# Summing residual and bias in DRAM, and starting the first local block 12 units sooner, in a post-norm attention kernel on eight cores

## The chip, the cores and the metric

The kernel runs as one program on the 8 cores of one Trainium2 chip; each core has its own sequence of the batch and shares no data with the others. A core has TensorE (PE, matmuls, with weight loads PEld), VectorE (DVE), ScalarE (ACT), GpSimd (POOL) and SyncE (SP), which here only issues transfers. Sixteen DMA engines of the core serve the transfers that SP issues (the hardware queue, q1) and those that POOL issues (the software queue, q0; every transfer that casts or accumulates goes there). The metric is the device time of the slowest core in microseconds. Shown before: a median of 2079.31 us over 3 runs (2078.56 to 2081.32).

## The reference

Each core gets x of 2048 tokens by 1024 features. The first layer is dense causal attention with 16 heads and a distance-dependent factor on the scores, then a residual sum and a layer norm. The second is a two-layer stack of local attention (windows of 512) and a gated feed-forward, then the last norm.

```
# layer 0
x = layernorm(x + attn(x, Wq, Wk, Wv, Wo, bo, rel_emb))
#   attn: scores = (q . k) * rel_emb[clip(|i-j|, 0, 16)], causal softmax, ctx @ Wo + bo
x = layernorm(x + ffn_stack(x, ...))
#   ffn_stack, for l in range(2):
#     h = shift_token(x); q, k, v = h @ wqkv[l]; l2norm, rotary, local attention
#     x = x + o @ wo[l]
#     h = layernorm(shift_token(x)); a, g = split(h @ w1[l] + b1[l])
#     x = x + (a * gelu(g)) @ w2[l] + b2[l]
```

What the change touches is the first line: `x + ctx @ Wo + bo`, its norm, and the first of the eight local blocks (512 tokens of one of the two local layers) that reads the result.

## The kernel before

**The order of work.** `timeline()` puts every task on one axis of positions and sorts them; each engine's program walks the sorted list `TIMELINE` and emits what it has to do for a task. So positions set only the order on each engine. When something runs is decided by semaphores and by what stands ahead of it in the same engine's program.

**Dense stage.** Heads go in 8 pairs. A pair has 36 units (`UNITS`), over 4 rows of 512 queries (`qt` 0 to 3, with 3, 7, 11 and 15 units): a unit is a block of keys against a row, with scores on PE ("U", L635), the near-diagonal factor on VectorE (L956), the exponential on ScalarE (L1194), a triangular mask on POOL (L1415, L1419) and the context on PE ("X", L654). `D0` is the position of unit 0; below, positions are told in units from `D0`. While the units of pair p run, PE also projects queries and keys of pair p+1 ("DQ", "DK", L593), woven between them. Its weights wqk[p+1] are loaded by POOL (L1372, "DW") one phase of 36 units before the first projection that uses them. Between all this POOL issues 82 casting copies of later weights from DRAM to DRAM ("PC": wlB from wlH, L1437; wfB from wfH, L1440), one each 3 units, up to unit 253.

**Residual and bias.** SP loads the rows of x ("LDA", L1565 to L1573, first half after pair 3, and "LDS", L1618, for the last four chunks of 128 rows) into SBUF, and POOL adds the bias rows boH to each chunk there by an accumulating transfer ("AB", L1432): chunks 0 to 5 at units 174 to 214, the other ten after the dense stage. The first of them waits on POOL for the load of x.

**Output and first norm.** "OP" (L721) is half of an output projection of one 128-row chunk: 8 matmuls; 32 of these. VectorE adds the result to the chunk (L1041, L1043), takes statistics (L1051, L1054), and ScalarE applies the norm (L1271 and others); SP stores the chunk to x1spill (L1626). The first 6 chunks stand in the last dense units, the other ten (20 projections) in the first local block, four of them at its end.

**First local block.** Turned tiles of the normed rows ("TH", L741), values ("V", L757), eight projections of queries and keys ("QK", L768), each with a rotation and a norm ("NR", L776 and L780, with VectorE and POOL between them), scores ("S", L796), contexts ("AV", L814), output ("WO", L829), a shifted copy by SP ("XS", L1682 to L1691), statistics and a second norm on VectorE (L1125, L1137), turned again ("TN", L741), and then the feed-forward (L858, L879). Its weights come by "LDW" on SP (L1647) after the last context of pair 6, three ahead and five as buffers come free. The following seven blocks run beside the feed-forward of the block before.

Of the kernel before, what the change touches and what calls it, by code (L numbers as in the profile page):

```python
# [142 lines left out]
class Sig:  # L143
# [113 lines left out]
NG = 8 * NU  # L257
D0 = -400
ROW_GAP = 3.0
FIRST_LOCAL = D0 + 7 * NU + 21.3  # L260
# [17 lines left out]
def timeline():  # L278
# [23 lines left out]
    for n in range(NG):  # L302
        u = UNITS[n % NU]
# [12 lines left out]
    for p in range(1, 8):  # L316
# [7 lines left out]
        span = weight[NU * (p - 1):NU * (p - 1) + 33]  # L324
        filled = [sum(span[0:j]) / sum(span) for j in range(34)]
        for i, entry in enumerate(items):
            if entry:
                (kind, a, b), part = entry
                share = i / len(items)
                j = max(j for j in range(33) if filled[j] <= share)  # L330
# [12 lines left out]
    for ch in range(12):  # L343
        put(D0 + 4 * NU + 30 + 8 * ch if ch < 6 else start + 28.3 + 0.6 * (ch - 6), "AB", 0, ch)
    for j in range(4):
        put(start + 25, "LDS", 0, 12 + j)
        put(start + 34.3 + 0.6 * j, "AB", 0, 12 + j)
    for ch in range(16):
        for dh in range(2):
            g = 2 * ch + dh  # L350
            if ch < 4:
                at = D0 + 7 * NU + 9.5 + 1.0 * g
            elif ch < 6:
                at = D0 + 7 * NU + 22 + 2 * (g - 8)
            else:
                at = start + 33 + g - 12
            put(at, "OP", 0, ch, dh)
        put(at + 0.2, "L1S", 0, ch)
        put(at + 1.5, "L1R", 0, ch)
        put(at + 2.3, "L1N", 0, ch)  # L360
        put(at + 3.0, "L1A", 0, ch)
        put(at + 4.2, "L1O", 0, ch)
    put(start - 3, "ONES", 0)
    put(start + 57.2, "LDB", 0)
    put(3 * PHASE + 2, "LDB", 4)
    for n in range(8):
        base = PHASE * (n - 1) if n else FIRST_LOCAL
        early = base - PHASE if n else D0 + 7 * NU + 4
# [3 lines left out]
        for j, at in ((3, 11.5), (4, 11.6), (5, 13.5), (6, 15.5), (7, 17.5)):  # L372
            put(base + at - (6.5 if n else 0), "LDW", n, j)
        put(base - 8 if n else D0 + 7 * NU + 1, "TRIG", n)
        if n == 0:
            put(base, "COL", n)
            for d in range(8):
                put(base + 0.3 + d, "TH", n, d)
        else:
            put(FIRST_LOCAL + (0, 48, 56.5)[n] if n < 3 else 6 if n == 3 else base - 2 * PHASE + 24, "CB", n)  # L380
            for i in range(4):
                put(FIRST_LOCAL + 58 + 0.1 * i if n == 1 else base - 48 + 5 * i, "TD", n, i)
            base -= 6.5
        for i in range(4):
            put(base + 8.3 + i, "V", n, i)
        for j in range(8):
            put(base + 12.3 + j, "QK", n, j)
            put(base + 14.8 + j, "NR", n, j)
            put(base + 16.6 + j, "QN", n, j)
# [8 lines left out]
        for i in range(4):  # L398
# [5 lines left out]
            put(base + 57.9 + 0.1 * i, "B2", n, i)  # L404
# [6 lines left out]
    for n in range(8):  # L411
        base = PHASE * n
        for s, u in enumerate(FSLOTS):
            put(base + s - 9 if n or s >= 10 else FIRST_LOCAL + 53.4 + 0.1 * s, "LDF", n, s)
# [28 lines left out]
EARLY_OUT = 12  # L443

# [174 lines left out]
def tensor_scores(k, e, v, n):  # L619
    p, u = n // NU, UNITS[n % NU]  # L620
    s = k.ps[n % 2]
    if n % NU == 0:
# [18 lines left out]
def tensor_context(k, e, v, n):  # L641
    p, u = n // NU, UNITS[n % NU]
    if n % (4 * NU) == 0:
        e.wait_ge(*k.s.dones.at(p // 4))
        e.wait_ge(*k.s.freed_v.at(number("DV", p // 4, 15)))
    if u.first and n > 0:
        e.wait_ge(*k.s.norm.at(p if u.qt else p - 1, u.qt - 1 if u.qt else 3, 1))
# [55 lines left out]
def out_bank(k, t):  # L703
    i = 2 * t.i + t.j
    return k.gbank(BANK_NO[t]) if i < EARLY_OUT else k.bank(i % 4 // 2, i % 2)


def tensor_out(k, e, v, t):
# [7 lines left out]
    elif i < EARLY_OUT + 4:  # L716
        e.wait_ge(*k.s.prob.at(NG - 1))
    else:
        e.wait_ge(*k.s.opr.at(i - 4))
# [118 lines left out]
def tensor_ffn_in(k, e, v, n, s, u, part):  # L838
    if part == 0:
# [3 lines left out]
        if u.k >= 20 or (u.kind == "g" and u.k == 1):  # L843
            if n == 0:
                e.wait_ge(*k.s.opr.at(28 + in_bank(u)))
# [102 lines left out]
def vector_near(k, e, v, n):  # L948
    u = UNITS[n % NU]
# [10 lines left out]
def vector_dense_context(k, e, v, n, step):  # L960
    if step == 0:
        return
    p, qt = n // NU, UNITS[n % NU].qt
# [831 lines left out]
```

## Time and profile before

| | |
|---|---|
| median of 3 runs | 2079.31 us (2078.56 to 2081.32) |
| profiled execution | 2085.1 us |
| spans of its cores | 2072.0 to 2083.6 us, slowest core 3 |
| mean granted clock of the cores | 0.962 to 0.967 |
| busy in the span of core 3 | PE 1852.9 us (89%), ACT 996.6 (48%), DVE 895.7 (43%), POOL 584.8 (28%) |
| chain of waits that ended last, by engine | PE 69%, ACT 10%, issue 7%, DVE 6%, DMA 3% |
| DMA, share of 16 engines over the span | hardware queue 39.0%, software queue 28.7% |

How to read it: the chain and the busy time say that PE is the bound over the whole span. Where PE is thin is seen in stretches of time, and why is seen in the lists of waits, of which each line gives the waiting engine and its line, what released it, the total, the count and the longest. A transfer's "landing" is the time from its issue to its last byte.

### The profile page before, as it was taken

How to read it: one execution, taken by the hardware profiler on the slowest of the kernel's cores; microseconds unless marked ns; L12 is line 12 of the kernel's file. 1: busy time of each engine (PE TensorE's matmuls, PEld its weight loads, DVE VectorE, ACT ScalarE, POOL GpSimd, SP SyncE). 2: the span in 40 equal slices, each digit the busy share in tenths (PEclk: the TensorE clock that was granted, in tenths of full speed). 3: DMA queues.
4: the chain of work that ended last, by engine and by line, in shares of the span. 5: the costliest groups of instructions: out<-in, count | busy, mean ns of one | idle time of the engine just before them, and what ended most of it. 6: DMA issues, size and time to landing. Idle time of an engine off the chain costs nothing.

```text
span 2083.6 us, 29950 instructions; the slowest of 8 cores (2072.0 to 2083.6 us)
## 1 busy us (share of the span) xinstructions
PE 1852.9 (89%) x9112; PEld 777.1 (37%) x9112; DVE 895.7 (43%) x1488; ACT 996.6 (48%) x1191; POOL 584.8 (28%) x617
## 2 busy tenths in 40 slices
PE   6899998487977589999999999999999999999996
PEld 2333332122322233443443344344344344434442
DVE  2444433243455534515435343552544533545322
ACT  0477777388653237327525623723633561472310
POOL 4334333343133033124214312221312422331100
PEclk9999999798897899999999999999999999999998
DMA  9389999999647874454765766677568456634752
GB/s 132 61 112 104 110 127 133 130 135 124 121 132 182 198 186 117 140 194 138 174 195 155 171 190 181 151 210 225 144 173 235 139 157 195 204 97 129 207 153 98
DMA packets 148348, 320.79 MB, mean 154 GB/s; under 512 B 45442, under 2 KB 50306, under 8 KB 145252
## 3 DMA queue, kind: packets, MB, share of 16 engines
q1 hardware_dynamic: 134724, 239.56, 39.0%
q0 software_dynamic: 13472, 79.31, 28.7%
q8 instruction: 82, 1.34, 0.3%
q14 instruction: 70, 0.57, 0.1%
HBM read 340.43 MB, written 74.98 MB: 199 GB/s over the span
## 4 chain that ended last, share of the span: by engine, by line
PE 69%; ACT 10%; issue 7%; DVE 6%; DMA 3%; another core or an unknown queue 2%; SPq 1%; POOL 1%; ACTq 0%; DVEq 0%; POOLq 0%
PE PS L858 21%; PE PS L879 15%; PE PS L654 6%; PE PS L768 5%; PE PS L593 4%; PE PS L635 3%; PE PS L814 3%; PE PS L829 2%; PE PS L757 2%; PE PS L589 2%; ACT M L1194 2%; PE PS L796 2%; ACT M L1203 2%; PE PS L741 1%
## 5 line engine op out<-in xcount | busy, mean ns | idle before, releaser
L858 PE MATMUL PS<-M 128*128 128x512 bf16 (+1 forms) x2752 | 653.0, 382 | 4.0 <-ACT M L1344 2.2
L858 PEld LDWEIGHTS PS<-M 128*128 128x128 bf16 (+1 forms) x2752 | 260.5, 99 | 316.7 <-issue 40.0
L1194 ACT ACTIVATE M<-PS,DS 128x1024 bf16<-128x1024 f32 (+1 forms) x288 | 297.3, 1064 | 134.7 <-DVE PS L956 74.6
L879 PE MATMUL PS<-M 128*128 128x512 bf16 (+1 forms) x1408 | 331.9, 380 | 0.0
L1146 DVE SCALAR_TENSOR_TENSOR M<-PS,COL,M 128x512 bf16<-128x512 f32 (+1 forms) x176 | 130.5, 748 | 269.6 <-PE PS L858 145.8
L1529 POOL TENSOR_TENSOR M<-M,MSK 128x256 bf16<-128x256 bf16 (+1 forms) x152 | 141.1, 928 | 327.4 <-ACT M L1312 327.4
L1312 ACT ACTIVATE M<-PS,LMX 128x1024 bf16<-128x1024 f32 (+3 forms) x152 | 158.8, 1045 | 141.1 <-PE PS L796 135.4
L879 PEld LDWEIGHTS PS<-M 128*128 128x128 bf16 (+1 forms) x1408 | 137.2, 98 | 168.9 <-issue 28.2
L654 PE MATMUL PS<-M 128*128 128x512 bf16 (+3 forms) x640 | 169.0, 368 | 32.8 <-POOL M L1415 30.3
L593 PE MATMUL PS<-M 128*128 128x512 bf16 x512 | 144.8, 393 | 24.9 <-DMA M<-xB 19.3
L1513 POOL TENSOR_TENSOR M<-M 128x512 bf16<-128x512 bf16 x64 | 70.6, 1103 | 326.4 <-DVE M L1066 260.2
L635 PE MATMUL PS<-M 64*128 64x512 bf16 (+7 forms) x880 | 113.8, 310 | 45.5 <-ACT M L1194 44.5
L1344 ACT ACTIVATE M<-PS,COL 128x512 f32<-128x512 f32 (+1 forms) x176 | 114.0, 684 | 83.3 <-PE PS L858 82.1
L1540 POOL TENSOR_TENSOR M<-M 128x1024 f32<-128x1024 f32 x32 | 74.2, 2348 | 273.0 <-DVE M L1137 240.4
L768 PE MATMUL PS<-M 128*128 128x512 bf16 x512 | 122.5, 382 | 16.4 <-DVE M L1077 14.7
L1162 DVE TENSOR_TENSOR M<-M,PS 128x512 f32<-128x512 f32 x64 | 41.8, 689 | 187.1 <-PE PS L879 187.1
L956 DVE TENSOR_TENSOR PS<-PS,GNT 128x288 f32<-128x288 f32 (+1 forms) x96 | 53.0, 553 | 125.7 <-PE PS L635 125.2
L1066 DVE CAST M<-PS 128x512 bf16<-128x512 f32 x64 | 44.3, 692 | 144.7 <-PE PS L768 144.7
L635 PEld LDWEIGHTS PS<-M 64*128 64x128 bf16 x880 | 34.0, 94 | 164.0 <-issue 163.8
L1332 ACT ACTIVATE M<-PS,COL 128x512 bf16<-128x512 f32 x64 | 49.6, 778 | 90.3 <-PE PS L741 90.1
L654 PEld LDWEIGHTS PS<-M 128*128 128x128 bf16 x640 | 51.3, 100 | 106.2 <-issue 72.4
L796 PE MATMUL PS<-M 64*128 64x512 bf16 (+1 forms) x448 | 57.8, 305 | 37.1 <-ACT M L1312 37.1
(114 smaller groups left out, 2099.5 us busy)
## 6 DMA issues: line engine op xcount, KB each, us to landing
M<-wfB SPq DMA_DIRECT2D x520, 256.0 KB, 3.3
wfB<-wfH POOLq DMA_DIRECT2D x64, 512.0 KB, 27.1
M<-wlB SPq DMA_DIRECT2D x64, 512.0 KB, 5.4
wlB<-wlH POOLq DMA_DIRECT2D x16, 512.0 KB, 17.5
M<-boH POOLq DMA_DIRECT2D x16, 512.0 KB, 15.3
M<-TrigH SPq DMA_DIRECT2D x8, 1024.0 KB, 7.3
x1spill<-M SPq DMA_DIRECT2D x16, 512.0 KB, 4.2
xmid<-M SPq DMA_DIRECT2D x16, 512.0 KB, 5.6
```

The source lines that it names most:

```text
L593: mm = e.matmul(k.gbank(g), w, v.XB[:, c, 512 * t.i:512 * t.i + 512], start=c == 0, stop=c == 7)
L635: mm = e.matmul(s[:, 512 * h + lo:512 * h + hi], v.K[p % 2][rows, 128 * piece.c:128 * piece.c + 128], q[rows, at:at + hi - lo], start=True ...
L654: mm = e.matmul(k.bank(2, h)[:, piece.q:piece.q + piece.hi - piece.lo], v.V[p // 4][:, piece.c, p % 4, 64 * h:64 * h + 128], v.A[:, n % 7, ...
L768: mm = e.matmul(k.gbank(g), w[:, c, side, :], v.HT[:, c, :], start=c == 0, stop=c == 7)
L796: mm = e.matmul(k.bank(2, h)[:, part.lo:part.hi], v.KR[rows, t.i, key:key + 128], v.Q[rows, t.i, part.lo:part.hi], start=True, stop=True)
L858: mm = e.matmul(out, w[:, c, 0:rows], v.HN[n % 2][:, c, :], start=c == 0, stop=c == 7)
L879: mm = e.matmul(k.bank(i // 2, i % 2), v.MC[0:rows, kk, 128 * i:128 * i + 128], w[0:rows, kk % 2, :], start=kk == 0, stop=kk == 21)
L1146: e.scalar_tensor_tensor(v.MC[0:rows, kk, :], k.bank(in_bank(u) // 2, in_bank(u) % 2)[0:rows, :], k.COL[0:rows, n // 4, kk:kk + 1], v.G[kk ...
L1194: e.activation(v.A[:, n % 7, :, lo:512], s[:, :, lo:512], AF.Exp, bias=v.bias[p % 2][:, u.qt:u.qt + 1]).then_inc(*k.s.prob.tick(n))
L1312: e.activation(a[:, :, lo:hi], k.ps[2][:, :].rearrange("p (h t) -> p h t", h=2)[:, :, lo:hi], AF.Exp, bias=k.LMX[:, 4 + l:5 + l], scale=8. ...
L1344: e.activation(v.G[kk % 2][lo:hi, :], k.bank(in_bank(u) // 2, in_bank(u) % 2)[lo:hi, :], AF.Gelu, bias=k.COL[lo:hi, n // 4, 22 + kk:23 + k ...
L1529: e.tensor_tensor(a, a, mask, op=ALU.mult).then_inc(*k.s.smask.tick(q))
```

## The change

**Residual and bias.** A new DRAM tensor `xbo` is filled by four copies of x (2 MB each, SP, "XC", positions 12 to 36), and POOL adds the bias rows to it in DRAM by sixteen accumulating transfers at units 70 to 145. The loads of residual rows now read `xbo`; the first of them waits for all sixteen. VectorE no longer waits for bias rows in SBUF.

**Order of dense rows.** Units of pairs 6 and 7 are taken from a list: (6,3), (6,0), (6,2), (7,0), (6,1), (7,1), (7,2), (7,3) as (pair, row).

**The local block sooner.** `FIRST_LOCAL` goes from unit 273.3 to 261.2. The projections of queries and keys are 2 units apart instead of 1, the scores and what follows 11 positions later against `FIRST_LOCAL`, so that they stay about where they were. The first four chunks' output projections start at unit 252.3 (261.5 before), the late ones are spread anew, and six stand beside the second norm of the block, with the norms of the last three chunks behind it ("LAST_NORM").

```diff
+def dense_order():
+    out = [(p, u) for p in range(6) for u in UNITS]
+    for p, qt in ((6, 3), (6, 0), (6, 2), (7, 0), (6, 1), (7, 1), (7, 2), (7, 3)):
+        out += [(p, u) for u in UNITS if u.qt == qt]
+    return out
...
-FIRST_LOCAL = D0 + 7 * NU + 21.3
+LATE_STAGE = 28.6
+LAST_NORM = 76
+FIRST_LOCAL = D0 + 6 * NU + 45.2
...
-    for ch in range(12):
-        put(D0 + 4 * NU + 30 + 8 * ch if ch < 6 else start + 28.3 + 0.6 * (ch - 6), "AB", 0, ch)
...
+    for b in range(4):
+        put(D0 + 12 + 8 * b, "XC", 0, b)
+    for ch in range(16):
+        put(D0 + 70 + 5 * ch, "AB", 0, ch)
...
             if ch < 4:
-                at = D0 + 7 * NU + 9.5 + 1.0 * g
+                at = D0 + 6 * NU + 36.3 + 0.8 * g
...
         for i in range(4):
-            put(base + 8.3 + i, "V", n, i)
+            put(base + (8.3 if n else 5.5) + i, "V", n, i)
         for j in range(8):
-            put(base + 12.3 + j, "QK", n, j)
...
+            at = base + (12.3 + j if n else 9.7 + 2 * j)
+            put(at, "QK", n, j)
...
-        if t.i < 12:
-            e.wait_ge(*(k.s.ld_bo0.at(5) if t.i < 6 else k.s.ld_bo1.at(11)))
-        else:
-            e.wait_ge(*(k.s.ld_bs0, k.s.ld_bs1, k.s.ld_bs2, k.s.ld_bs3)[t.i - 12].at(t.i))
+        if t.i in (0, 4, 6, 8):
+            e.wait_ge(*x_ready(k, t.i // 4).at("b" if t.i >= 6 else "a"))
+        elif t.i >= 12:
+            e.wait_ge(*(k.s.ld_s0, k.s.ld_s1, k.s.ld_s2, k.s.ld_s3)[t.i - 12].at(t.i))
...
-def gpsimd_bias_rows(k, e, v, ch):
...
-    e.dma_start(out=x_chunk(k, v, ch), in_=k.boH, accum_op=ALU.add).then_inc(*done.tick(ch))
+def gpsimd_bias_rows(k, e, ch):
+    if ch % 4 == 0:
+        e.wait_ge(*(k.s.ld_xp0, k.s.ld_xp1, k.s.ld_xp2, k.s.ld_xp3)[ch // 4].at())
+    e.dma_start(out=k.xbo[128 * ch:128 * ch + 128, :], in_=k.boH, accum_op=ALU.add,
+                max_dma_last_dim=4096).then_inc(*k.s.ld_xc.tick(ch))
...
+def sync_residual_copy(k, e, b):
+    e.dma_start(out=k.xbo[512 * b:512 * b + 512, :], in_=k.xN[512 * b:512 * b + 512, :]
+                ).then_inc(*(k.s.ld_xp0, k.s.ld_xp1, k.s.ld_xp2, k.s.ld_xp3)[b].tick())
...
     if half == 0:
-        e.wait_ge(*k.s.ctxd.at(4 * NU - 1))
-        e.dma_start(out=k.X[0], in_=k.xN[0:512].rearrange("(i p) f -> p i f", p=128)
+        e.wait_ge(*k.s.ld_xc.at(15))
+        e.wait_ge(*k.s.ctxd.at(LAST_OF[3]))
+        e.dma_start(out=k.X[0], in_=k.xbo[0:512].rearrange("(i p) f -> p i f", p=128)
```

**Where instructions move.** First SP at the start of the program, after the change; TBL, GNT, COL, ROW and EYE are start tables, M is the large SBUF area.

```order
L1574 DMA TBL<-GC 128x16
L1576 DMA COL<-colH 128x64
L1577 DMA ROW<-rowH 128x128
L1576 DMA COL<-colH 128x64
L1577 DMA ROW<-rowH 128x128
L1578 DMA EYE<-EyeH 128x128
L1582 DMA xbo<-xN 32x16384 x4
L1590 DMA M<-xbo 128x4x1024
L1592 DMA M<-xbo 128x2x1024
```

The four copies stand directly behind the tables, with none of the later waits ahead of them; before, the row behind EYE was the load of x that waits for the end of pair 3.

Second, SP where the first local block's weights are issued, before the change:

```order
L1595 DMA M<-TrigH 128x2048
L1647 DMA M<-wlB 128x2048 x3
L1626 DMA x1spill<-M 128x1024 x6
L1647 DMA M<-wlB 128x2048 x4
L1571 DMA M<-xN 128x2x1024
```

and after it:

```order
L1622 DMA M<-TrigH 128x2048
L1653 DMA x1spill<-M 128x1024 x2
L1674 DMA M<-wlB 128x2048 x3
L1653 DMA x1spill<-M 128x1024 x2
L1674 DMA M<-wlB 128x2048 x3
L1653 DMA x1spill<-M 128x1024
L1674 DMA M<-wlB 128x2048
```

Two stores of normed chunks now stand ahead of the first three weight loads.

Third, POOL just ahead of the weights of pair 6 (the row with wqk), before the change:

```order
L1415 TENSOR_TENSOR M<-M,MSK 128x2x128
L1440 DMA wfB<-wfH 16x8192
L1419 TENSOR_TENSOR M<-M,MSK 128x2x256
L1437 DMA wlB<-wlH 16x16384
L1415 TENSOR_TENSOR M<-M,MSK 128x2x128
L1437 DMA wlB<-wlH 16x16384 x3
L1415 TENSOR_TENSOR M<-M,MSK 128x2x128
L1372 DMA M<-wqk 128x2048
```

and after it:

```order
L1459 DMA wfB<-wfH 16x8192
L1450 DMA xbo<-boH 128x1024
L1444 TENSOR_TENSOR M<-M,MSK 128x2x256
L1456 DMA wlB<-wlH 16x16384
L1450 DMA xbo<-boH 128x1024
L1440 TENSOR_TENSOR M<-M,MSK 128x2x128
L1456 DMA wlB<-wlH 16x16384 x2
L1450 DMA xbo<-boH 128x1024
L1456 DMA wlB<-wlH 16x16384
L1440 TENSOR_TENSOR M<-M,MSK 128x2x128
L1397 DMA M<-wqk 128x2048
```

Of the sixteen bias-row transfers fifteen come ahead of these weights; three of them are in these rows. The wait for the residual load is gone from POOL's queue here.

## Rows read from the trace of the kernel before

**Rows 1.** Stretches of core 3: busy by engine (instructions), clock, DMA share, GB/s.
```profile
360.00:420.00 60.00, 28.14 (x152) 9.37 (x151) 16.65 (x30) 24.66 (x30) 18.31 (x24) 0.74 0.90 125
...
600.00:640.00 40.00, 20.92 (x77) 7.39 (x76) 24.88 (x38) 16.71 (x24) 21.86 (x24) 0.74 0.65 169
...
680.00:740.00 60.00, 31.23 (x129) 15.13 (x128) 27.17 (x55) 14.26 (x23) 9.73 (x5) 0.76 0.83 212
```

**Rows 2.** Waits of PE in 0 to 520 us: total us, times, longest.
```profile
PE PS L654 <- POOL M L1415: 29.8, 6, 28.0
PE PS L593 <- DMA M<-xB: 19.3, 1, 19.3
```

**Rows 3.** Timeline of PE: start, us, instructions, idle before and releaser.
```profile
370.17 1.04 PE L593 MATMUL PS<-M 128*128 128x512 bf16 x4
399.20 1.01 PE L654 MATMUL PS<-M 128*128 128x512 bf16 x2 [27.99 <-POOL M L1415]
...
575.81 1.89 PE L757 MATMUL PS<-M 128*128 128x512 bf16 x8 [0.28 <-issue]
```

**Rows 4.** Waits of POOL in 0 to 560 us.
```profile
POOL M L1432 <- DMA M<-xN: 38.7, 1, 38.7
```

**Rows 5.** Waits of PE in 600 to 740 us.
```profile
PE PS L741 <- DVE M L1137: 14.1, 1, 14.1
...
PE PS L721 <- DVE M L1043: 7.1, 1, 7.1
PE PS L768 <- DVE M L1077: 4.6, 3, 2.7
PE PS L780 <- DVE M L1066: 3.0, 4, 0.8
```

**Rows 6.** DMA queues, 8:40 us, then 260:300 us: packets, MB, share of 16 engines.
```profile
q0 software_dynamic: 3762, 4.73, 103.3%
...
q0 software_dynamic: 448, 5.24, 100.7%
```

**Rows 7.** DMA queues in 320 to 390 us.
```profile
q0 software_dynamic: 530, 6.85, 84.2%
q1 hardware_dynamic: 530, 2.11, 13.5%
```

**Rows 8.** DMA queues, 598 to 614 us, then 632 to 646 us.
```profile
q1 hardware_dynamic: 1021, 3.97, 85.0%
...
q0 software_dynamic: 595, 2.20, 88.3%
```

**Rows 9.** Timeline of SP's queue at the start.
```profile
7.59 0.74 SPq L1559 DMA_DIRECT2D EYE<-EyeH  x1
```

**Rows 10.** Landings: xB issued 2.3, wqk 249, wqk and xN 310, wqk 399 us.
```profile
M<-xB POOLq DMA_DIRECT2D x1, 1024.0 KB, 16.8
...
M<-wqk POOLq DMA_DIRECT2D x1, 512.0 KB, 29.8
...
M<-xN SPq DMA_DIRECT2D x1, 1024.0 KB, 85.7
M<-wqk POOLq DMA_DIRECT2D x1, 512.0 KB, 31.1
...
M<-wqk POOLq DMA_DIRECT2D x1, 512.0 KB, 17.6
```

**Rows 11.** Landings: wlB issued from 508.7 us, the last wfB of 511.3 us.
```profile
M<-wlB SPq DMA_DIRECT2D x3, 512.0 KB, 41.4
...
wfB<-wfH POOLq DMA_DIRECT2D x1, 256.0 KB, 37.8
```

**Rows 12.** Timeline of POOL: weights of pairs 5 and 6, and the last copy.
```profile
249.45 0.57 POOL L1372 DMA_DIRECT2D M<-wqk  x1
...
309.94 0.58 POOL L1372 DMA_DIRECT2D M<-wqk  x1
...
511.34 0.54 POOL L1440 DMA_DIRECT2D wfB<-wfH  x1
```

More of the change, by code:

```diff
@@ L257 @@
 NG = 8 * NU
+def dense_order():
[3 more added lines that the diff above has]
+    return out
+ORDER = dense_order()
+FIRST_OF = [min(n for n in range(NG) if ORDER[n][0] == p) for p in range(8)]
+LAST_OF = [max(n for n in range(NG) if ORDER[n][0] == p) for p in range(8)]
 D0 = -400
 ROW_GAP = 3.0
-FIRST_LOCAL = D0 + 7 * NU + 21.3
+LATE_STAGE = 28.6
+LAST_NORM = 76
+FIRST_LOCAL = D0 + 6 * NU + 45.2
 def woven(p):
@@ L323, in timeline @@
                 items += [(item, part) for part in range(4 if item[0] in ("DQ", "DK", "DV") else 1)]
-        span = weight[NU * (p - 1):NU * (p - 1) + 33]
-        filled = [sum(span[0:j]) / sum(span) for j in range(34)]
+        slots = 28 if p == 7 else 33
+        span = weight[NU * (p - 1):NU * (p - 1) + slots]
+        filled = [sum(span[0:j]) / sum(span) for j in range(slots + 1)]
         for i, entry in enumerate(items):
@@ L329, in timeline @@
                 share = i / len(items)
-                j = max(j for j in range(33) if filled[j] <= share)
+                j = max(j for j in range(slots) if filled[j] <= share)
                 at = base + 0.55 + j + (share - filled[j]) / (filled[j + 1] - filled[j])
@@ L342, in timeline @@
     start = FIRST_LOCAL
-    for ch in range(12):
-        put(D0 + 4 * NU + 30 + 8 * ch if ch < 6 else start + 28.3 + 0.6 * (ch - 6), "AB", 0, ch)
-    for j in range(4):
-        put(start + 25, "LDS", 0, 12 + j)
-        put(start + 34.3 + 0.6 * j, "AB", 0, 12 + j)
+    for b in range(4):
+        put(D0 + 12 + 8 * b, "XC", 0, b)
+    for ch in range(16):
+        put(D0 + 70 + 5 * ch, "AB", 0, ch)
+    for j in range(3):
+        put(start + LATE_STAGE, "LDS", 0, 12 + j)
+    put(ended + 0.3, "LDS", 0, 15)
     for ch in range(16):
@@ L351, in timeline @@
             if ch < 4:
[L352 removed]
+                at = D0 + 6 * NU + 36.3 + 0.8 * g
             elif ch < 6:
[L354 removed]
+                at = D0 + 6 * NU + 52 + 2.5 * (g - 8)
+            elif ch < 13:
+                at = start + 40 + 1.4 * (g - 12)
             else:
[L356 removed]
+                at = start + 63 + 0.9 * (g - 26)
             put(at, "OP", 0, ch, dh)
[L358 to L362, printed above, removed]
+        if ch < 13:
+            for kind, step in (("L1S", 0.2), ("L1R", 1.5), ("L1N", 2.3), ("L1A", 3.0), ("L1O", 4.2)):
+                put(at + step, kind, 0, ch)
+        else:
+            for kind, step in (("L1S", -6.8), ("L1R", 0.2), ("L1N", 0.3), ("L1A", 0.4), ("L1O", 0.5)):
+                put(start + LAST_NORM + step + 0.2 * (ch - 13), kind, 0, ch)
     put(start - 3, "ONES", 0)
[L364 removed]
+    put(start + LAST_NORM + 2, "LDB", 0)
     put(3 * PHASE + 2, "LDB", 4)
@@ L443 @@
 EARLY_OUT = 12
+LATE_OUT = [2 * t.i + t.j for t in TIMELINE if t.kind == "OP" and 2 * t.i + t.j >= EARLY_OUT]
+OUT_NO = {i: q for q, i in enumerate(LATE_OUT)}
 def bank_order():
@@ L1580, in sync_program @@
     for t in TIMELINE:
-        if t.kind == "LDA":
+        if t.kind == "XC":
+            sync_residual_copy(k, e, t.i)
+        elif t.kind == "LDA":
             sync_residual(k, e, t.i)
@@ L1617, in sync_stage @@
         e.wait_ge(*k.s.prob.at(NG - 1))
-    e.dma_start(out=v.S3[ch - 12], in_=k.xN[128 * ch:128 * ch + 128, :]
+    e.dma_start(out=v.S3[ch - 12], in_=k.xbo[128 * ch:128 * ch + 128, :]
                 ).then_inc(*(k.s.ld_s0, k.s.ld_s1, k.s.ld_s2, k.s.ld_s3)[ch - 12].tick(ch))
@@ L1747, in build_program @@
     k.xmid = dram("xmid", [S, DM], kind="Internal")
+    k.xbo = dram("xbo", [S, DM], kind="Internal")
     k.xb = [dram(f"xb{l}", [S + 1, DM], BF16, "Internal") for l in (0, 1)]
```

75 lines of the change are left out of this document (34 added, 41 removed), and 4 rows, old and new, of the table DMA_SIGNALS.

## The prediction

> **What bounds the kernel now.** I read the spans first: the profiled execution took 2085.1 us, its slowest core (3) spanned 2083.6 us, and the median of the runs shown is 2079.3 us, so sums made on the profile come out 5.8 us above the median; 0.2% (4 us) is what a measurement can tell from no change. Then I read TensorE (PE) by stretches. After about 740 us the second half of the program is nearly solid PE work, and the change leaves it alone. Before that PE is thin in the stretch 360 to 420 us and in the passage from dense attention to the first local block, 600 to 740 us [rows 1]. So I read who PE waited for. At the start it is the first load of xB, 19.3 us. At 370 us it is a triangular mask on GpSimd (POOL), 28 us in one piece [rows 2, 3]. POOL had stood for 38.7 us at the first bias-row DMA, which waits for the residual rows of xN [rows 4]. Over 360 to 420 us the granted clock averages 0.74 of full speed. In 600 to 740 us the waits are many and short [rows 5].
>
> The queues are the last view, and this change lives in them. In 8 to 40 us the software queue (POOL's) alone takes all time of the 16 engines [rows 6], with input loads; in 260 to 300 us it does so again, with the weight copies wlB and wfB. The dense stage runs at the edge of what the DMA engines can move: a copy issued then lands tens of microseconds later, and that delay does not shrink. What is added in these two stretches is therefore added to a full queue.
>
> **Part 1: copying x to xbo.** SyncE issues four copies of 2 MB right behind its start tables. Their places in the table (units 12 to 36) hold nothing back, since no wait stands ahead of them: in the order they come directly after EYE, which was issued at 7.6 us [rows 9]. They then share the engines with xB, whose first block lands 16.8 us after its issue at 2.3 us [rows 10]; PE waits for it and starts at once, and then eats a block in about 10 us, as fast as they come. How do two queues share? In 320 to 390 us each got 530 packets, but the software queue moved 6.85 MB and the hardware queue 2.11 MB [rows 7]: turns go by packet, bytes by packet size. A packet of xB is about 1.26 KB (4.73 MB in 3762 [rows 6]), a piece of the copy is up to 64 KB. So the copies should run nearly alone and PE's start slips by their whole duration. Even if the pieces were small, the last block of xB would end later by all that the engines did for others, less a few us of reserve. The duration: a plain hardware transfer into SBUF moved 3.97 MB in 85% of 16 us, 292 GB/s, so 8.39 MB take 29 us [rows 8]; if reading and writing DRAM costs like the weight copies (131 GB/s out, twice that in, 393 GB/s together [rows 6]), 16.8 MB take 43 us. I take the middle: **+36 us** (29 to 43).
>
> The Trainium skill, "DMA: Bandwidth & Descriptors", section "Queues, rings and completion order", says each engine goes round-robin between queue rows packet by packet; by that rule too the term is the full duration, and the equal packet counts agree. The same page, "Latency and other measured facts", gives some 207 to 214 GB/s in each direction for DRAM to DRAM copies, which as an estimate makes 40 us and the total 4 us longer; no row here shows a plain DRAM copy.
>
> **Part 2: POOL no longer stands at the bias rows.** The bias rows now wait for the copy, which is long done at unit 70. The 27.99 us of PE go [rows 3]: **-28 us**, and up to 2 more for the low clock behind it.
>
> **Part 3: sixteen accumulates into DRAM, units 70 to 145.** Before, six went into SBUF in the later dense phases and ten after it. Now all sixteen stand in POOL's queue ahead of the weights of head pairs 5 and 6. Such an accumulate of 0.52 MB took 3.0 us into SBUF (2.20 MB in 88.3% of 14 us, 178 GB/s [rows 8]); with its target in DRAM it moves 1.57 MB there, which at 393 GB/s takes 4.0 us. Those are the ends, and 3.3 is what I take, nearer to the row of the same kind of transfer. The queue does not drain: the weights of pair 5 landed 29.8 us after issue, those of pair 6, issued 60.5 us later, 31.1 us [rows 10, 12]. A pair's weights are issued one phase of 36 units, 60.5 us, before the first projection that uses them. Pair 5: eight accumulates ahead, 29.8 + 26 = 56, in time. Pair 6: fifteen, 31.1 + 49.5 = 80.6, late by **+20 us** (16 to 31). PE works in order, so scores and contexts queued behind that projection wait too, and with them ScalarE and VectorE. Pair 7 finds the queue shortened by the wait to 60 us and is just in time.
>
> **Part 4: the first local block 12 units sooner.** Its weights (three loads on SyncE's queue) are still issued after the last context of pair 6, at unit 260, where they were at 256; but their first use, the values projection, moves from unit 281.6 to 266.7. Before, they landed 41.4 us after issue, together with the last weight copy (37.8 us after 511.3 us), at 549 to 550 us [rows 11, 12]; PE came for them at 575.8 us [rows 3], a reserve of 26 us. After: PE comes 14.9 units sooner relative to that last copy, at 1.68 us each 25 us: 40 us behind it instead of 64.5. And the queue is longer: 60 us left by part 3, plus the 20 us it grew before between pair 7's weights (17.6 us to land [rows 10]) and the last copy, minus 13 to 15 us for five accumulates that were in that growth, plus 11 us for the 3.1 MB of residual rows at 292 GB/s, which are now loaded only after the last accumulate: 78 us, and the loads land with the drain, at 79. Two 0.5 MB stores of the first norm also stand ahead of them in SyncE's queue now. PE waits 79 - 40 = **+39 us** there (3 if the queue is only as long as before, 45 at most). Residual rows themselves: issued some 90 us behind unit 145, 86 us to land as before [rows 10], needed at unit 252: hidden by about 30 us.
>
> **Part 5: what the interleaving gives.** The 7.1 us of PE behind the bias rows (L721) go; the rotation chain's waits (L768, L780: 7.6 us) lie under dense units; six output projections, 10 us of PE, stand in the 14.1 us gap ahead of L741, and the last three norms leave that chain; the clock, 0.74 and 0.76 in these stretches, should gain about 6 us [rows 1, 5]. Against it about 5 us for local scores that no longer have output projections beside them at first, and 2 us because the weights of block 1 are issued behind the last stores. So -7 - 8 - 10 - 6 + 7 = **-24 us** (-38 if the whole gap closes and the two charges don't come, -10 if local scores and norms only trade places).
>
> **Sum.** 36 - 28 + 20 + 39 - 24 = +43 on 2085.1, 2128 in the profiled execution, **2122 us** against the median. The case's own range is 2085 to 2150: the start at 29 and the values wait at its lower end on one side, everything near its upper end on the other.
>
> **Rivals.**
> (a) Everything at its upper end: 43 - 28 + 31 + 45 - 10 = +81, 2160. For it: two cores share a memory and do this at the same time; against: all ends at once.
> (b) The accumulates do not fill the queue. This is the case on the other side, and it decides at one price: 31.1 + 15a must stay under 60.5, so a below 2.0 us. Then nothing waits for pair 6, and the local weights wait about 5 us: 36 - 28 + 5 - 24 = -11, 2068. For it: the sixteen read the same 0.5 MB over and over, which may come cheaper than fresh rows; against: 3.0 us with an easier target.
> (c) The copies give way to xB, so that the start stays: 2122 - 36 = 2086. Against: the engines were at 103% without them [rows 6].
> (d) Both (b) and (c), the change doing just what its edits aim at: -28 - 24 + 5 = -47, 2032.
>
> **Chances.** Forecast 0.48, (a) 0.10, (b) 0.18, (c) 0.08, (d) 0.16. Slower by over 0.2%: nearly all of the forecast, (a), and a third of (c): 0.60. Within: 0.06. Faster: (b) mostly, (d), a third of (c): 0.34. The range reaches down into (d) and up through part of (a): 2040 to 2150.
>
> **What would show it.** The first projection starts near 55 us instead of 19.3; if it starts at 20, part 1 is wrong. No wait of POOL at the bias-row line. A PE wait for wqk at the start of pair 6's projections (about 20 us), with weights landing near 80 us; if they land under 60, part 3 is wrong. A wait of PE at the first values projection (L782 of the changed kernel) for wlB of some 40 us. The gap ahead of the first turned tiles of block 0 shrinks from 14.1 us to about 4. Time after 740 us of the old profile should be the same, only shifted; if it isn't, something outside this reasoning moved.

## The result: 5.5% slower, and the profile after

The changed kernel takes 2193.6 us (median; 2192.4 to 2195.7) beside 2080.3 us of the kernel before in the same job: ratio 1.0547 [1.0528, 1.0565]. The direction was forecast, the size was not: 113 us were lost where the forecast had 42, and the time lies above the whole range (2040 to 2150). Some executions of the kernels run in a slower state, with a lower granted clock on half of the cores: the ratios below leave them out and the medians do not, which makes up to 2 us. The profiled execution took 2193.4 us, its slowest core (5) spanned 2191.8 us at a mean granted clock of 0.949.

The list of waits answers to [rows 2, 5]. TensorE (PE), 0 to 860 us: line waiting, what released it, total, count, longest.

```profile
PE PS L618 <- DMA M<-wqk: 63.2, 3, 36.2
PE PS L618 <- DMA M<-xB: 61.3, 1, 61.3
PE PS L782 <- DMA M<-wlB: 40.4, 2, 26.2
PE PS L660 <- ACT M L1219: 36.0, 43, 2.8
PE PS L766 <- DVE M L1162: 10.0, 1, 10.0
PE PS L614 <- DMA M<-wvP: 9.2, 1, 9.2
```

The 28 us at the triangular mask are gone, and so is the wait at the late bias rows. In their place stand four waits for transfers, 174 us together, where before there were 19.3 for xB and 10.1 for the second block's wlB. The instructions of PE in order of time show them in place (start, duration; in brackets the idle time ahead and what ended it), beside those of [rows 3]:

```profile
61.28 5.80 PE L618 MATMUL PS<-M 128*128 128x512 bf16 x16 [61.28 <-DMA M<-xB]
76.31 8.58 PE L614 MATMUL PS<-M 128*128 128x512 bf16 x32 [9.23 <-DMA M<-wvP]
...
371.87 1.01 PE L618 MATMUL PS<-M 128*128 128x512 bf16 x2 [12.77 <-DMA M<-wqk]
465.49 1.01 PE L618 MATMUL PS<-M 128*128 128x512 bf16 x2 [36.21 <-DMA M<-wqk]
537.85 1.01 PE L618 MATMUL PS<-M 128*128 128x512 bf16 x2 [14.21 <-DMA M<-wqk]
...
668.90 3.57 PE L782 MATMUL PS<-M 128*128 128x512 bf16 x8 [26.16 <-DMA M<-wlB]
...
818.81 1.94 PE L766 MATMUL PS<-EYE,M 128*128 128x128 f32 x8 [9.96 <-DVE M L1162]
```

Three head pairs (5, 6 and 7) wait for their weights, not one. The last line, the first turned tiles of block 0, stood here before:

```profile
712.55 1.94 PE L741 MATMUL PS<-EYE,M 128*128 128x128 f32 x8 [14.14 <-DVE M L1137]
```

So 106 us are lost by then, of the 108 that lie between the two profiled spans (2083.6 and 2191.8). The landings of the weights of pairs 5, 6 and 7, to be read beside 29.8, 31.1 and 17.6 us in [rows 10]:

```profile
M<-wqk POOLq DMA_DIRECT2D x1, 512.0 KB, 71.2
...
M<-wqk POOLq DMA_DIRECT2D x1, 512.0 KB, 103.4
...
M<-wqk POOLq DMA_DIRECT2D x1, 512.0 KB, 105.8
```

The queues while PE stands at its start, 20 to 58 us (packets, MB, share of the 16 engines' time), beside [rows 6]:

```profile
q1 hardware_dynamic: 137, 5.77, 86.6%
q0 software_dynamic: 140, 0.33, 10.0%
```

One packet each in turn. A packet of the copy holds 42 KB and one of xB 2.4 KB at most, so the copies take 87% of the time and xB gets 0.33 MB in 38 us. The copies move 5.77 MB in 0.866 x 38 us, 175 GB/s. Last, two stretches (wall time; busy us and instructions of PE, its weight loads, VectorE, ScalarE, GpSimd; granted clock, DMA share, GB/s), which answer to [rows 1]:

```profile
420.00:480.00 60.00, 20.41 (x110) 6.66 (x109) 11.46 (x23) 19.80 (x24) 9.20 (x14) 0.69 1.02 112
640.00:680.00 40.00, 13.69 (x56) 5.30 (x57) 1.42 (x2) 6.46 (x9) 1.15 (x1) 0.58 0.70 132
```

Over the stretches with a long wait the granted clock averages 0.69 and 0.58 of full speed. It is still low when PE works again: in 668.9 to 680.0 us, right behind the wait for the local weights, PE was busy all the time at 0.80, and in 537.8 to 550.0, behind the wait for pair 7, at 0.76. As an estimate from these rows, 2 to 3 us were lost behind each of the two.

### The profile page after: what moved, and what is told of

The parts are those of the page before. It is cut to its first block, busy times and chain, and to the rows that moved or that the text cites. A ratio compares the mean times of both kernels' runs of the same rounds, so it can differ in the third digit from the quotient of the medians.

```text
span 2191.8 us, 29943 instructions; the slowest of 8 cores (2182.1 to 2191.8 us)
## 1 busy us (share of the span) xinstructions
PE 1861.2 (85%) x9112; PEld 778.2 (36%) x9112; DVE 895.3 (41%) x1488; ACT 997.0 (45%) x1191; POOL 588.8 (27%) x617
## 4 chain that ended last, share of the span: by engine, by line
PE 66%; ACT 10%; issue 7%; DVE 6%; another core or an unknown queue 6%; DMA 4%; POOL 0%; SPq 0%; ACTq 0%; DVEq 0%; POOLq 0%
PE PS L883 20%; PE PS L904 14%; PE PS L679 5%; PE PS L793 4%; PE PS L618 4%; PE PS L660 3%; DMA M<-wlB 3%; PE PS L839 3%; PE PS L782 2%; PE PS L854 2%; PE PS L614 2%; ACT M L1219 2%; PE PS L821 2%; PE PS L746 2%
## 5 line engine op out<-in xcount | busy, mean ns | idle before, releaser
L618 PE MATMUL PS<-M 128*128 128x512 bf16 x512 | 148.2, 400 | 130.1 <-DMA M<-wqk 63.2
L1532 POOL TENSOR_TENSOR M<-M 128x512 bf16<-128x512 bf16 x64 | 71.7, 1120 | 312.9 <-DVE M L1091 254.5
L793 PE MATMUL PS<-M 128*128 128x512 bf16 x512 | 121.8, 381 | 11.6 <-DVE M L1102 10.5
L618 PEld LDWEIGHTS PS<-M 128*128 128x128 bf16 x512 | 41.7, 100 | 189.0 <-issue 159.7
L1426 POOL TENSOR_TENSOR M<-M 128x512 bf16<-128x512 bf16 x64 | 67.3, 1056 | 126.6 <-DVE M L928 90.6
L1440 POOL TENSOR_TENSOR M<-M,MSK 128x256 bf16<-128x256 bf16 x64 | 43.4, 679 | 204.8 <-ACT M L1219 204.4
L782 PE MATMUL PS<-M 128*128 128x512 bf16 x256 | 63.8, 394 | 40.4 <-DMA M<-wlB 40.4
```

What stands on the lines that cost most here:

```text
L618: mm = e.matmul(k.gbank(g), w, v.XB[:, c, 512 * t.i:512 * t.i + 512], start=c == 0, stop=c == 7)
L782: mm = e.matmul(k.gbank(g), v.HT[:, c, 128 * t.i:128 * t.i + 128], w[:, c % 4, :], start=c == 0, stop=c == 7)
L793: mm = e.matmul(k.gbank(g), w[:, c, side, :], v.HT[:, c, :], start=c == 0, stop=c == 7)
```

## Experiments

Times are medians, and ratios are to runs of the kernel before on the same chip, whose medians were 2078.5 to 2083.5 us.

**1. Take the parts out.** Four kernels, to split the 113 us.

gate_copy holds the copies back until the last block of xB has landed:

```
 def sync_residual_copy(k, e, b):
+    if b == 0:
+        e.wait_ge(*k.s.ld_xb3.at())
     e.dma_start(out=k.xbo[512 * b:512 * b + 512, :], in_=k.xN[...])
```

> The changed kernel, with the four copies of x held until the last block of xB has landed. Theory (waits add up): the first projection starts at 19 us again and the 9 us wait for wvP is gone, so 51 us of the start come back; the copies run between 50 and 110 us, where the engines were half idle, and the queue that the accumulates meet at unit 70 is the same. 2194 - 51 = 2143, less if copies slow the second wvP. Rival (the engines are the bound over the whole dense stage, so bytes only move): the start comes back but the weights of pairs 4 to 7 come later by as much, and the time stays above 2180.

Measured: 2158.2 us, ratio 1.0371 [1.0355, 1.0386]. PE's start is back where it was, but only 35 of 51 us are:

```profile
PE PS L618 <- DMA M<-wqk: 80.8, 3, 37.4
...
PE PS L618 <- DMA M<-xB: 19.3, 1, 19.3
```

The time lies between the two expectations (2143, and above 2180). The waits for pair weights grew by 17.6 us. The copies now run beside the first weight copies, whose queue starts the dense stage some 15 us longer and does not make that up: the weights of pairs 3, 4, 5 and 6 land after 26, 36, 85 and 120 us (10, 19, 71 and 103 in the changed kernel). So a good part of what the copies cost at the start comes back at the pairs when they are issued later.

no_accum leaves out the sixteen accumulates (so bo is missing); no_extra_dma leaves out the copies too and reads xN; before_no_bias is the kernel before with no accumulates. In each the issuing line becomes nothing, and the waits for what is left out go with it (code cut):

```
         elif t.kind == "AB":
-            gpsimd_bias_rows(k, e, t.i)
+            pass
```

> The changed kernel without the sixteen bias-row accumulates (the bias bo is left out of the result); the copies stay at the start. Theory: the start stays late (first projection at 61 us), the 63 us of waits for pair weights go, and of the 26 us at the local weights all but about 5 go: 2194 - 63 - 21 = 2110. Rival (the copies alone fill the queue): waits for pair weights stay above 20 us and the time above 2140.

> The changed kernel without copies and without accumulates (bo left out, residual rows read from x): only the new order is left. Theory: start, pair weights and POOL's stand all gone: 2194 - 51 - 63 - 21 = 2059, and against the old kernel without bias rows (about 2045) the new order is worth nothing or costs some. Rival: the new order gives the 24 us that were forecast, hidden so far by the late queue: 2025.

> The kernel before without its sixteen bias-row accumulates (bo left out), in its own order. Theory: POOL's 38.7 us at the residual load go, with 28 us of PE, and the 7 us at L721 in the first local block: 2080 - 28 - 7 = 2045. Rival: without the pause the weight copies are further behind and PE waits for pair weights instead: 2065 or more.

Measured: 2112.1 [ratio 1.0129 to 1.0163], 2059.9 [0.9884 to 0.9914] and 2042.9 us [0.9797 to 0.9830], each within 3 us of what was expected. That splits the change:

| step | from | to | us |
|---|---|---|---|
| bias rows leave the old place | 2080.3 | 2042.9 | -37 |
| new order of work | 2042.9 | 2059.9 | +17 |
| four copies | 2059.9 | 2112.1 | +52 |
| sixteen accumulates into DRAM | 2112.1 | 2193.6 | +81 |

In no_accum pair 6's weights land after 31.9 us, as before, and no pair waits:

```profile
M<-wqk POOLq DMA_DIRECT2D x1, 512.0 KB, 31.9
```

With the accumulates they land after 103.4: 71.5 us for the fifteen that stand ahead, 4.8 us each. At pair 5, with eight ahead, it is 71.2 against 28.8 us, 5.3 each. The waits for wqk and the first local weights grow by 63.2 + 9.8 = 73 us; the other 8 of the 81 I ascribe to the low clock behind them. In no_extra_dma and before_no_bias the two waits that matter for the new order:

```profile
537.53 3.57 PE L782 MATMUL PS<-M 128*128 128x512 bf16 x8 [16.47 <-DMA M<-wlB]
```

```profile
669.61 1.94 PE L741 MATMUL PS<-EYE,M 128*128 128x128 f32 x8 [14.58 <-DVE M L1137]
```

The first is of the new order without any added transfer: its values projection waits 16.5 us for the local weights. The second is the gap ahead of the turned tiles in the old order, which the interleaving was to close. In the new order that gap is still 10.0 us, although 48 output-projection matmuls now stand right ahead of it.

**2. The price of an accumulate.** accum_8 issues only those of the even chunks (odd chunks get no bo):

```
-            gpsimd_bias_rows(k, e, t.i)
+            if t.i % 2 == 0:
+                gpsimd_bias_rows(k, e, t.i)
```

> The changed kernel (2193.6 us) with eight instead of sixteen accumulates into DRAM (those of the even chunks; the odd chunks get no bo). Theory A: the transfer queue of the dense stage is full from 120 us on, so each accumulate costs its 4.5 us of queue, and they are paid in proportion once the slack of the pair weights is used up: 31 + 4.5 x 7.5 = 65 us for pair 6, late by 5 instead of 36, pairs 5 and 7 in time, waits for wqk 5 to 10 us in all; with the local weights less late: 2120 to 2130. Theory B: each accumulate costs 5.1 us from the first one on: 2193.6 - 41 = 2153. Rival: eight cost nothing at all, 2112.

Measured: 2152.4 us, ratio 1.0355 [1.0306, 1.0403], so the first eight cost 40 us and the second eight 41. Theory A missed by 22 to 32 us; the proportional count, theory B, was right. Pair 6:

```profile
M<-wqk POOLq DMA_DIRECT2D x1, 512.0 KB, 69.8
```

69.8 - 31.9 = 38 us for eight, again 4.7 each. What I had wrong was the slack: PE waited 16.3 us for this load, so it tolerates a landing of 53.5 us, not 60.5 (no pair had waited ahead of it here; in the changed kernel, pair 5 tolerated 58.4 us). PE also waited 7.6 us for pair 7, and 6.7 us longer than in no_accum for the first local weights: 31 of the 40 us stand in waits. Pair 7 needs no accumulate to be near its edge. In no_extra_dma its weights land so, where they took 17.6 us before:

```profile
M<-wqk POOLq DMA_DIRECT2D x1, 512.0 KB, 43.3
```

**3. How two queues share.** copy_small cuts the copies into pieces of 1 KB:

```
     e.dma_start(out=k.xbo[512 * b:512 * b + 512, :], in_=k.xN[...],
+                max_dma_last_dim=1024)
```

> The changed kernel (2193.6 us) with the four residual copies cut into smaller pieces (1024 instead of the whole rows run together). Theory: the two queues take turns packet by packet, so small pieces give xB a share near one half: its first block lands near 35 us instead of 61, the last near 75, and TensorE's start loses some 25 us instead of 51: 2168 us, between 2155 and 2180. Rival 1: what counts is the bytes that the engines must move before the last block of xB, however cut: the first wait gets shorter but waits between the blocks take its place, 2190 or more. Rival 2: small pieces make the copies themselves slower, so that they overlap the accumulates and the pair weights too: over 2200.

Measured: 2159.4 us, ratio 1.0362 [1.0328, 1.0396], 34 us faster than the changed kernel. Queues from 20 to 58 us:

```profile
q0 software_dynamic: 2682, 3.25, 59.9%
q1 hardware_dynamic: 2688, 2.74, 42.4%
```

Again nearly packet for packet, and now xB gets its bytes. The first block lands as early as before, and PE's waits for xB are four short ones:

```profile
PE PS L618 <- DMA M<-xB: 39.1, 4, 20.3
```

With wvP, 1.8 us, that is 41 us at the start instead of 70.5. For the engine time that they take, the copies run at 2.74 MB in 0.424 x 38 us, 170 GB/s, nearly as before. In wall time they end later, as they hold 42% of the engines and not 87%: in 75 to 120 us they still move 3.97 MB. So of the two things that the prediction held together, the turns by packet explain 29 of the 51 us lost at the start, and 22 us stay (41 beside 19.3 before), which fits the total of bytes; nothing here separates these.

**4. The local weights.** order_weights_first is no_extra_dma with SyncE's first three loads of wlB ahead of the first norm's stores; order_copies_later is no_extra_dma with all 41 weight copies of layer 1 moved from the dense stage to the feed-forward phase (two of the expectations miscount them as 49).

```
-        put(early + (22 if n else 0), "LDW", n, 0)
+        put(early + (22 if n else -3.5), "LDW", n, 0)
```

```
-        put(D0 + 10 + 3 * (41 + j), "PC", 1, j)
+        put(5 + 5 * j, "PC", 1, j)
```

> no_extra_dma (bo left out, 2059.9 us) with the first three loads of the local weights ahead of the first norm's stores in SyncE's order and 3.5 units sooner in the table; their wait on the last context of pair 6 stays. Theory: the 16.5 us wait for wlB is the transfer queue, so taking SyncE's stores out of the way gives back only what SyncE stood at them, 0 to 5 us: 2055 to 2060. Rival: SyncE stood at the stores until the first rows were normed, and that is what made the loads late: wait near 0, 2044 us.

> no_extra_dma (the changed kernel without residual copies and without accumulates, bo left out: 2059.9 us) with the 49 casting copies of layer 1's weights moved out of the dense stage into the feed-forward phase. Theory: the 16.5 us that TensorE waits at the first values projection for wlB are the length of the transfer queue at that moment; without the copies the three loads of local weights land in under 20 us and the wait goes: 2043 us. Rival: the loads are issued too late whatever the queue holds (behind the last context of pair 6 and the stores of the first norm), then the wait stays at 12 us or more and the time at 2055 or more. Second rival: the copies disturb the feed-forward phase, 2060 or more although the wait is gone.

Measured: 2051.8 us, ratio 0.9867 [0.9852, 0.9882], and 2099.0 us, 1.0096 [1.0081, 1.0111]. With the loads first, the wait falls from 16.5 to 7.7 us and the time by 8.1, where I had given SyncE's stores 0 to 5 us:

```profile
528.06 3.57 PE L782 MATMUL PS<-M 128*128 128x512 bf16 x8 [7.69 <-DMA M<-wlB]
```

With a short queue the first wait goes altogether, with the stores left where they are. But the copies come back as waits for feed-forward weights, which the kernel before has nowhere, and 2099 is far from the 2043 that I expected:

```profile
PE PS L883 <- DMA M<-wfB: 45.8, 5, 20.2
```

So the shorter queue alone removes the wait of 16.5 us, and SyncE's order alone about half of it: the loads are late by both, and the shares can't be added. This other place for the copies costs more than it gives.

**5. What the interleaving is worth.** order_free is order_weights_first, and before_free is before_no_bias, both with the last 12 of those copies moved:

```
-        put(D0 + 10 + 3 * (41 + j), "PC", 1, j)
+        put(D0 + 10 + 3 * (41 + j) if j < 29 else 5 + 5 * (j - 29), "PC", 1, j)
```

> order_weights_first (new order, no residual copies, no accumulates, bo left out; 2051.8 us, with 7.7 us of wait for the first local weights) with the last 12 of the 41 weight copies of layer 1 moved from the dense stage to the feed-forward phase, so that the queue is short when the local weights are issued. Theory: TensorE's wait at the first values projection goes, and the passage is as long as in the kernel before without bias: the interleaving by itself is worth 0. So the time is that of before_free within 3 us; both have the same later copies, whose cost in the feed-forward phase (up to 12 of 41 parts of 39 us, 11 us) is in both. Rival (what the prediction said): the interleaving gains 15 to 24 us when nothing it needs is late, and order_free is faster than before_free by that.

> before_no_bias (the kernel before without bias rows, bo left out; 2042.9 us) with the same last 12 weight copies of layer 1 moved to the feed-forward phase. It is the other half of the comparison with order_free. Before_no_bias has no wait for the first local weights, so it should gain nothing in the dense stage and pay 0 to 11 us in the feed-forward phase: 2043 to 2054.

Measured: 2051.1 us, ratio 0.9838 [0.9823, 0.9853], and 2046.8 us, 0.9825 [0.9811, 0.9838]. Neither waits for the first local weights. The first turned tiles of block 0, in order_free and then in before_free:

```profile
668.98 1.94 PE L766 MATMUL PS<-EYE,M 128*128 128x128 f32 x8 [11.55 <-DVE M L1162]
```

```profile
669.15 1.94 PE L741 MATMUL PS<-EYE,M 128*128 128x128 f32 x8 [15.14 <-DVE M L1137]
```

The values projection starts at 521.1 us in the one and at 541.4 in the other, 20 us sooner, and both reach the end of the passage within 0.2 us. Behind it the new order has gained nothing either. The values projections of the second block, in order_free and then in before_free:

```profile
696.19 3.57 PE L782 MATMUL PS<-M 128*128 128x512 bf16 x8 [13.03 <-DMA M<-wlB]
```

```profile
693.24 3.57 PE L757 MATMUL PS<-M 128*128 128x512 bf16 x8 [11.94 <-DMA M<-wlB]
```

It is 3 us behind there, and 4 at the end, where the two intervals overlap. The interleaving only lets work trade places.

**6. The bias rows in the old order.** All with the kernel before, its accumulates still in SBUF and nothing left out; only the place of the first six moves:

```
-        put(D0 + 4 * NU + 30 + 8 * ch if ch < 6 else ..., "AB", 0, ch)     # units 174 to 214
+        put(D0 + 6 * NU + 4 * ch if ch < 6 else ..., "AB", 0, ch)          # bias_later, 216 to 236
+        put(D0 + 5 * NU + 17 + 2 * ch if ch < 6 else ..., "AB", 0, ch)     # bias_mid, 197 to 207
+        put(D0 + 5 * NU + 26 + 1.5 * ch if ch < 6 else ..., "AB", 0, ch)   # bias_best, 206 to 213.5
```

> The kernel before with one change: the six bias-row accumulates of chunks 0 to 5 are issued by GpSimd at units 216 to 236 instead of 174 to 214. Theory: GpSimd stood 38.7 us at the first of them only because the rows of xN were not there yet; 42 units later they are, so GpSimd never stands, TensorE loses the 28.0 us wait at the triangular mask, and nothing that is needed soon is queued behind. The 7 to 10 us wait at the rotation behind the later bias rows (L721) stays. 2052 us, between 2045 and 2060. Rival: the six accumulates now come just ahead of the loads of the local stage, which are late by as much as they move (3.0 us each, 18 us), of which the reserve of 26 us hides all or not: up to 2070. Other rival: with the stall gone, the next scarce thing (weights of pair 7) takes its place, 2070 to 2080.

> The kernel before with one change: the six bias-row accumulates of chunks 0 to 5 are issued at units 197 to 207 instead of 174 to 214 (bias_later had 216 to 236 and gave 2071.0 us). Theory: an accumulate lands 54 us after its issue wherever it stands in this stretch, because the transfer queue is full. At 216 the last one landed at 506 us, and TensorE waited 15.8 us for the sum of the first chunk at 514 us. At 197 to 207 they land by about 460 us, ahead of the first output projection at 490 us, and the rows of xN are there when GpSimd comes. So the 15.8 us go and the 28 us at the mask stay gone: 2055 us, between 2050 and 2060. Rival: GpSimd still stands at xN for part of the 38.7 us: 2060 to 2070. Second rival: pair 7's weights or the local weights are late by what the accumulates move (18 us): 2065 or more.

> The kernel before with the first six bias-row accumulates at units 206 to 213.5: nine units behind bias_mid (2062.6 us), where GpSimd still stood 15.7 us and TensorE 9.5, and ahead of bias_later (2071.0 us), where TensorE waited 15.8 us for the sum. Theory: nine units are 15 us, so GpSimd no longer stands; issued between 405 and 418 us and landing 54 us later, the rows are there by 472 us, and the first sum is wanted at 490. Both waits are gone: 2053 us, between 2049 and 2058. Rival: the rows land later than that, because the queue is not drained by any stand, and TensorE waits up to 5 us: 2058 to 2062.

Measured: 2071.0 [0.9954 to 0.9975], 2062.6 [0.9862 to 0.9921] and 2052.2 us [0.9838 to 0.9866]; expected were 2052, 2055 and 2053, so the first two missed. Too late, and the accumulates, which land 43 to 62 us after their issue here, keep PE waiting for the sum (bias_later):

```profile
514.66 3.57 PE L721 MATMUL PS<-M 128*128 128x512 bf16 x8 [15.81 <-DVE M L1041]
```

Too soon, and GpSimd still stands at xN, and PE behind its mask (bias_mid):

```profile
POOL M L1432 <- DMA M<-xN: 15.7, 1, 15.7
```

```profile
PE PS L654 <- POOL M L1415: 11.8, 7, 9.5
```

Between them both go (bias_best, GpSimd's wait at the same line):

```profile
POOL M L1432 <- DMA M<-xN: 1.7, 1, 1.7
```

The landing times are no constant of this stretch: in bias_mid, behind GpSimd's stand, the accumulates land after 26 to 40 us, and the 54 us for every place that its expectation counts on is not borne out.

bias_best computes all that the reference asks and beats both kernels, the one before by 1.5%. It is the one thing the change was right about, the stand of GpSimd, without any transfer added.

bias_copies_later adds the move of all 41 copies to bias_later:

> bias_later, and the 49 casting copies of layer 1's weights are issued in the feed-forward phase of layer 0 (one every 5 units from unit 5) instead of in the dense stage of layer 0. Theory: the dense stage is relieved of their bytes, so weights of the pairs land in 15 to 20 us instead of 30, but before is no longer limited by them once GpSimd does not stand; the same as bias_later within 5 us, about 2050. Rival 1: the copies now compete with the weight loads of the feed-forward phases, which wait: 2060 to 2080. Rival 2: the clock and the short waits of the dense stage profit: 2040.

Measured: 2111.2 us, ratio 1.0134 [1.0111, 1.0158]: 40 us worse than bias_later by the medians and 35 by the ratios, where the same move cost 39 net on the other side (experiment 4). All three expectations missed it. PE waits 34.3 us for feed-forward weights here (45.8 in order_copies_later): at one copy of 512 KB written every five units, that phase has no room for them.

order_sbuf_bias is order_weights_first with the accumulates as in the kernel before, in SBUF, the first six at units 197 to 207, nothing left out:

> The new order of work (interleaved pairs 6 and 7, local block 12 units sooner, first local weights ahead of the stores: order_weights_first, 2051.8 us without bias) with the bias rows as in the kernel before, added in SBUF, those of chunks 0 to 5 at units 197 to 207; nothing is left out. Theory: the early six are hidden as in bias_mid; the late ten wait for rows that are loaded only after the last dense context and then for their own 3 us each, and the late output projections now start sooner after that, so TensorE waits 10 to 15 us there: 2064 us, between 2058 and 2072, so not better than bias_mid. Rival: the spread-out late projections leave enough work to hide them, 2053 us, and the new order is as good as the old one or better once bias is counted.

Measured: 2081.5 us, ratio 0.9992 [0.9972, 1.0012], 17 us above the expectation and 19 above bias_mid. Its GpSimd and PE waits say where:

```profile
POOL M L1457 <- DMA M<-xN: 26.3, 2, 14.7
```

```profile
PE PS L839 <- POOL M L1554: 16.9, 2, 14.6
```

Of the two stands one is that of bias_mid. The other is at the late rows of xN, with local masks queued behind it on GpSimd for which PE waits 14.6 us. I had looked for this wait at the output projections, and it came from the queue behind the waiting instruction.

## Why the prediction was wrong

**The start: mechanism right, term mis-sized.** +36 (29 to 43) was forecast; it is 42 at xB and 9 at wvP, 51 us, and 52 by leaving the copies out. Turns by packet and the large packets were read rightly from [rows 7]: the queues moved 137 packets beside 140, and 2688 beside 2682. The Trainium skill's rule of round-robin by packet ("DMA: Bandwidth & Descriptors", "Queues, rings and completion order") agrees with these counts. The rate was too high at both bounds. A DRAM to DRAM copy moved 175 GB/s, by which 8.39 MB take 48 us. Read and written bytes together, that is 350 GB/s and not 393, so the upper end of 43 was too low by 5 us, and the 36 that I took, halfway to a plain load into SBUF (292 GB/s), by 7 more. By the bytes written alone (131 GB/s for the weight copies) the upper end would have been 64 us. The same page of the Trainium skill ("Latency and other measured facts") gives 207 to 214 GB/s for copies of tiles from DRAM to DRAM. The estimate from it, 40 us, was nearer than my middle and still too short, with another queue at work here.

**GpSimd's stand: right.** -28 was forecast. Taking all bias rows away from the old order brings 37, of which the 28 are the mask, 7 the wait at L721; bias_best gets 28 back by a shift alone.

**The accumulates: the step that failed most.** +20 (16 to 31) was forecast; 63.2 us of pair-weight waits came, and 81 in all. Three parts of it were wrong. The price was 3.3 us (ends 3.0 and 4.0), measured 4.7 to 4.8 at pair 6 and 5.3 at pair 5: the 1.57 MB of an accumulate ran at 331 GB/s (in 4.75 us) and not at 393, and I had gone nearer to the price of the easier target. This made pair 6's weights land after 103.4 us and not 80.6, 23 us more. The slack of a pair was taken as 60.5 us, measured 53.5, 7 us more. So pairs 5 and 6 together were late by 49 us (12.8 and 36.2) and not by 20. Pair 7, taken as just in time, was late by another 14.2 us. Pair 7 is the instructive one: its 17.6 us in [rows 10] were not the lasting state of the queue but the effect of GpSimd's stand: it issued nothing for 38.7 us, and in 385 to 398 us the software queue took only 35.7% of the engines' time. Where GpSimd doesn't stand ahead of it and the copies keep their places, the same load lands after 39.5 to 44.4 us, in the old order (bias_later, bias_mid, bias_best, before_no_bias) as in the new (no_extra_dma, order_free). By itself that cost nothing (in no_accum it landed after 43.6 us and no pair waited), but it took away the room that the accumulates needed. Rival (b), by which the accumulates cost nothing, needed a price under 2.0 us.

**The local weights: right place, size wrong, and for another reason.** +39 was forecast, 26.2 came. Of these 16.5 are there with no transfer added, a case for which the prediction had 3 us. In the changed kernel PE comes 35 us behind the last weight copy (issued at 607.9 us; forecast 40), and the loads land 61 us behind it (forecast 79). With no transfer added, in no_extra_dma, PE comes 35 us behind that copy too, and the loads still land 51 us behind it, where before it was 39: they are issued 16 us after the copy, and before it was 3 us ahead of it. The added transfers made only 10 us of the wait. The prediction named the stores ahead of the loads and gave them nothing; putting the loads first takes 8.8 us off.

**The interleaving: the mechanism failed.** -24 (-10 at the least) was forecast; it is 0 at the end of the passage (order_free and before_free 0.2 us apart), and the medians, 2051.1 and 2046.8 us, show no gain. I had added up the gaps that the moved work could fill, and never asked what the work that had filled that time would then do. The gap ahead of the turned tiles waits on VectorE's norm (L1162), and six output projections in it shortened it by 4 us, not by 10; as I read it, local scores, rotation and norms that used to overlap the tail had gone forward with the rest; that was not tested by itself.

**The sum again, with what was measured:** 51 - 37 + 63 + 26 + 0 = 103 us, of the 108 between the profiled executions (113 between the medians). Another 4 are the second block's local weights (14.2 us instead of 10.1). The low clock behind the four long waits, a few us each by the rows above, was not isolated and can't be read off this sum.

Rival (a), all ends at once, 2160 us, was the nearest of the cases and still too low, as two of its ends rested on the same rates. The range was too narrow above for these rates, and because it counted on a gain from the interleaving. Two sums in the prediction are off besides: the best case of part 5 comes to -35 by its own terms, not -38, and the lower end of the case's range to 2079, not 2085. Neither moves the forecast. What the prediction named as signs: a start near 55 us (61), no GpSimd wait at the bias rows (none), weights of pair 6 near 80 us (103), a values wait near 40 (26), a gap of 4 us ahead of the turned tiles (10); behind these tiles the time was to be the same, and it was within 2 us (1371 and 1373).

## What to carry to other kernels

Where a stretch runs at a DMA share of 1.0, price every added transfer by the queue, not by its own length, and look which landings were short only because the issuing engine had stood still: removing the stand removes them too. Move a waiting instruction before adding data paths around it: one line in a table was worth 28 us, and starting nine units sooner cost 10 us of it, ending 22 units later 19. And where work is moved forward to fill gaps, compare the end of the whole passage, not the gaps.

## What the hardware showed that I had not expected

- A copy from DRAM to DRAM in pieces of 1 KB moved 170 GB/s beside another queue, in packets of 42 KB 175 GB/s, both for the engine time taken. The size of the pieces decided who else got through, and hardly the copy's rate.
- An accumulate of 0.52 MB into DRAM costs 4.7 to 4.8 us of the software queue, whether eight or fifteen stand ahead of the same load (5.3 at the load before it), though all read the same bo rows.
- SyncE waited 463 us for the last accumulate, which cost nothing, since nothing behind it in that queue was due:

```profile
SPq L1588 <- DMA xbo<-boH: 462.9, 1, 462.9
```
